# A message-passing layer on one core: waits, loads and node tiles re-ordered, and the transposes moved behind both pre-activations

**Trace summary.** How to read it: one execution, slowest core, us unless ns; L and a number is a source line. 1 busy time by engine, 2 the same in 40 slices (tenths; PEclk the granted TensorE clock), 3 DMA queues, 4 the chain that set the end, 5 groups by cost and what they waited for, 6 DMA issues and landing times.

```text
span 1312.6 us, 29704 instructions
## 1 busy us (share of the span) xinstructions
PE 1202.7 (92%) x6818; PEld 803.5 (61%) x6879; DVE 1086.1 (83%) x1959; ACT 718.1 (55%) x2101; POOL 703.0 (54%) x671
## 2 busy tenths in 40 slices
PE   4558999999974999999999999999999999969998
PEld 2225588888872555555555555555555555469997
DVE  7768899999984989989999989989899898824553
ACT  1134455555544666666666666666666666512232
POOL 0136367777777766666666666666666666300000
PEclk9779999999997999999999999999999999979999
DMA  7133433333324766667666676766766668765300
GB/s 215 53 94 113 116 107 123 122 124 117 121 85 133 213 194 195 193 193 197 196 194 194 191 199 196 195 193 190 201 195 193 196 195 172 146 184 166 96 21 27
DMA packets 120587, 204.97 MB, mean 156 GB/s; under 512 B 20381, under 2 KB 80788, under 8 KB 120538
## 3 DMA queue, kind: packets, MB, share of 16 engines
q0 software_dynamic: 44256, 142.09, 38.2%
q1 hardware_dynamic: 65606, 45.22, 12.4%
q10 hardware_dynamic: 10676, 17.05, 4.3%
HBM read 164.63 MB, written 39.52 MB: 156 GB/s over the span
## 4 chain that ended last, share of the span: by engine, by line
PE 71%; DVE 12%; DMA 6%; issue 5%; POOL 3%; ACT 1%; POOLq 1%; SPq 1%; DVEq 0%; ACTq 0%
PE ps L1111 16%; PE ps L1122 13%; PE ps L1070 8%; PE ps L1180 7%; PE ps L1113 7%; PE ps L1128 4%; DVE S L889 4%; PE ps L1126 4%; PE ps L1171 3%; PE ps L1100 3%; PE ps L1102 2%; PE ps L1048 1%; PE ps L1054 1%; PE ps L1058 1%; DMA mid<-B_dram,w_node 1%
## 5 line engine op out<-in xcount | busy, mean ns | idle before, releaser
L1111 PE MATMUL ps<-A,selT 125*128 x960 | 379.7, 477 | 3.1 <-ACT x_ring L631 1.0
L955 DVE TENSOR_TENSOR mid<-ps,mid 128x1024 f32<-128x1024 f32 x240 | 293.9, 1225 | 75.4 <-PE ps L1113 64.1
L499 POOL DMA_INDIRECT mid<-B_dram,w_node x240 | 232.2, 967 | 136.7 <-DVE hid_lo L962 92.8
L499 POOL DMA_INDIRECT mid<-B_dram,rec x240 | 233.7, 974 | 127.0 <-DVE hid_lo L962 76.4
L640 ACT ACTIVATE hid_hi<-mid 128x512 fp32r<-128x512 f32 x240 | 151.6, 632 | 231.0 <-DVE mid L955 231.0
L1122 PE MATMUL ps<-hid,sel 128*125 128x512 f32 x480 | 244.9, 591 | 0.0
L1111 PEld LDWEIGHTS ps<-A,selT 125*128 125x128 f32 x960 | 161.8, 191 | 128.5 <-issue 119.4
L485 POOL DMA_INDIRECT records<-mid,block_row x114 | 156.3, 1371 | 61.5 <-DVE mid L882 32.3
L1070 PE MATMUL ps<-tiles,S 125*128 125x208 bf16 x1690 | 155.3, 253 | 11.4 <-issue 8.7
L1113 PE MATMUL ps<-w_edge,eT 128*128 128x512 bf16 x420 | 164.7, 392 | 0.0
L947 DVE TENSOR_TENSOR S<-S,ps 125x512 f32 x240 | 163.1, 680 | 1.8 <-PE ps L1122 1.8
(11 more groups left out here) (201 smaller groups left out, 1683.4 us busy)
## 6 DMA issues: line engine op xcount, KB each, us to landing
rec<-records SPq DMA_DIRECT2D x120, 66.0 KB
w_node<-records SPq DMA_DIRECT2D x120, 66.0 KB
B_dram<-rec ACTq DMA_DIRECT2D x25, 250.0 KB
U_dram<-selb ACTq DMA_DIRECT2D x25, 250.0 KB
late<-U_dram SPq DMA_DIRECT2D x25, 250.0 KB
mid<-B_dram,rec POOLq DMA_INDIRECT x240, 3.8
mid<-B_dram,w_node POOLq DMA_INDIRECT x240, 3.8
mid<-in_edge_attr_dram SPq DMA_DIRECT2D x28, 117.2 KB
```

The costliest lines, as they stand in the source:

```text
L499: nc.gpsimd.indirect_dma_start(g[:, s % RING, u, :], None, B_dram[:, :], bass.IndirectOffsetOnAxis(ap=rec_i[s][:, u, 0:1], axis=0)).then_i ...
L955: v.tensor_tensor(g[:, s % RING, :, :], z_ps[s % 2], g[:, s % RING, :, :], ALU.add).then_inc(z_summed, 1)
L1111: mm(z_ps[b][:, u, :], selT[0:NP, b, u, :], A[:, ds(k, 1), n, :].rearrange("p t h -> p (t h)"), start=n == 0, stop=False)
```

**Starting point.**

| | before |
|---|---|
| time, median of 3 (lowest, highest) | 1314.34 us (1313.89, 1315.07) |
| profiled execution, its own time / span | 1314.22 us / 1312.6 us |
| granted TensorE clock, mean of the span | 0.973 |
| busy: PE / DVE / ACT / POOL | 92% / 83% / 55% / 54% |
| chain that ended last, by engine | PE 71%, DVE 12%, DMA 6%, issue 5%, POOL 3% |
| first sorting group's one-hots begin on DVE (L889) | 156.81 us |
| last sorting group's one-hots (L889) on DVE | 388.13 us |
| first pair's sum with the gathered rows (L955) | 416.14 us |
| first transpose of S in the last stage (L1163) | 1159.02 us |
| masking (L901) of two of the last groups begins, in the chain | 371.29 and 378.49 us |

**Task.**

```python
h = jnp.maximum(layernorm(x), 0.0)                    # 3125 nodes x 256
node_i, node_j = h[src], h[dst]                       # 53125 edges
msg_input = jnp.concatenate([node_i, node_j, edge_attr_16], axis=-1)
hid = jax.nn.relu(msg_input @ mW1 + mb1)              # 53125 x 512
aggregated = jax.ops.segment_sum(hid @ mW2 + mb2, src, num_segments=3125)
update_input = jnp.concatenate([h, aggregated], axis=-1)
u = jax.nn.relu(update_input @ uW1 + ub1)
out = x + h + u @ uW2 + ub2
```

**Patch.** Seven things move, and no arithmetic changes. (1) The 11 later node tiles are spread over all sorting groups, where they followed every second group. (2) The 25 zeroing DMAs of the last pairs are issued a few per node tile, where SP and GpSimd issued them all at tile 2; the tail-zeroing DMA goes behind the small weight copies. (3) The four count products on PE come ahead of PE's waits for the weights. (4) A memset of 5120 columns of S goes from GpSimd to VectorE. (5) The order of the x buffers and of some waits at the loop's start changes. (6) w_upd is loaded early in the pair loop, and w_out has a semaphore of its own, on which only the first output waits. (7) In the pair loop the transposes of pair j + 1 follow both `pre_relu` of pair j, where they stood between them.

```diff
     def tile_after(s):
-        t = FRONT + (s - 1) // 2
-        return t if s % 2 == 1 and t < NT else None
+        for t in range(FRONT, NT):
+            if s == NG - 1 - (NT - 1 - t) * (NG - 2) // (NT - 1 - FRONT):
+                return t
+        return None
...
-        x_t = x_more + [carve(NP, D), x_ring[0:NP, 0, :]]
+        x_t = [carve(NP, D), x_ring[0:NP, 0, :]] + x_more
...
             for t in range(FRONT):
                 turn_over(t)
                 if t == 2:
-                    zero_last_pairs(sp, 0, 0, ZSP)
+                    sp.wait_ge(last_pair_set, 1)
+                    sp.wait_ge(tail_zeroed, 16)
+                if t >= 2:
+                    for i in range(2 * (t - 2), min(2 * (t - 1), ZSP)):
+                        zero_last_pair(sp, 0, i)
...
-            over_pairs(sp, load_records)
-
-            sp.wait_ge(cnt_set, 1)
-            sp.dma_start(cnt_dram[:, :], cnt_sb).then_inc(cnt_stored, 16)
+            for j in range(LOADS):
+                load_records(j, j, 0)
+            sp.wait_ge(A_set, NT)
+            sp.wait_ge(B_set, NT)
             for b in range(2):
                 sp.wait_ge(upd_stored[b], 16 * (KH // 2))
             sp.dma_start(w_upd[:, :, :], upd_dram.rearrange("k p h -> p k h")).then_inc(upd_loaded, 16)
+            over_later_pairs(sp, load_records)
+
+            sp.wait_ge(cnt_set, 1)
+            sp.dma_start(cnt_dram[:, :], cnt_sb).then_inc(cnt_stored, 16)
             sp.wait_ge(transposed, NPAIR)
-            sp.dma_start(w_out, uW2.rearrange("(k p) h -> p k h", p=128)).then_inc(upd_loaded, 16)
+            sp.dma_start(w_out, uW2.rearrange("(k p) h -> p k h", p=128)).then_inc(out_loaded, 16)
...
                 if t == 2:
-                    zero_last_pairs(pool, 1, ZSP, NT)
+                    pool.wait_ge(last_pair_set, 1)
+                    pool.wait_ge(tail_zeroed, 16)
+                if t >= 2 and ZSP + t - 2 < NT:
+                    zero_last_pair(pool, 1, ZSP + t - 2)
...
-                if s == NG - 2:
-                    pool.wait_ge(masked_set, NG)
-                    pool.wait_ge(onehot_set, NG)
-                    for r in range(2):
-                        pool.wait_ge(xh_stored[r], 16 * (NT // 2 + 1 - r))
-                    gp.memset(S_flat[:, 2 * Q0:], 0.0).then_inc(S_zeroed, 1)
...
+            dve.wait_ge(masked_set, NG)
+            for r in range(2):
+                dve.wait_ge(xh_stored[r], 16 * ((NT - 1) // 2))
+            v.memset(S_flat[:, 2 * Q0:], 0.0).then_inc(S_zeroed, 1)
             finish_stage(NG - 2)
             finish_stage(NG - 1)
...
             pe.wait_ge(q_set, 1)
-            pe.wait_ge(w_loaded, 16 * (3 + KH))
-            pe.wait_ge(we_placed, 16 * (NSLOT + 3))
+            pe.wait_ge(cells_set, 1)
+            # the four count products, then_inc(cells_summed, 1)
...
-            pe.wait_ge(cells_set, 1)
-            # the four count products, then_inc(cells_summed, 1)
+            pe.wait_ge(w_loaded, 16 * (3 + KH))
+            pe.wait_ge(we_placed, 16 * (NSLOT + 3))
             transpose_h(0)
...
                 pre_relu(j, s, 0, k)
+                pre_relu(j, s, 1, k)
                 if not is_last(j, NPAIR - 1):
                     transposes(j + 1, (s + 1) % LOADS)
-                pre_relu(j, s, 1, k)
                 if not first:
                     sums(j - 1, (s - 1) % LOADS, 1)
                     sums(j - 1, (s - 1) % LOADS, 0)
...
-            pe.wait_ge(upd_loaded, 32)
+            pe.wait_ge(upd_loaded, 16)
...
             def output(t, r):
+                if isinstance(t, int) and t == 0:
+                    pe.wait_ge(out_loaded, 16)
```

More of the change, by code:

```diff
@@ L268, in gnn_layer_kernel @@
                                                          sem("pair_done"), sem("S_added"))
-        upd_loaded = sem("upd_loaded")
+        upd_loaded, out_loaded = sem("upd_loaded"), sem("out_loaded")
         late_loaded = [sem(f"late_loaded{b}") for b in range(2)]
@@ L308, in over_pairs, with over_later_pairs @@
                 step(j, j, 0)
+            over_later_pairs(eng, step)
+        def over_later_pairs(eng, step):
             with eng.Fori(0, (NPAIR - 2 * LOADS) // UNROLL) as i:
@@ L327, in gnn_layer_kernel, with zero_last_pair @@
         pair_v = records.rearrange("(j b) (h w) -> j (b h) w", b=PBLK, h=2)
[L329 to L334, removed]
+        def zero_last_pair(eng, share, i):
+            k = eng.value_load(last_pair[0:1, i:i + 1], min_val=0, max_val=NPAIR + NT - 1)
+            eng.dma_start(pair_v[ds(k, 1), :, :].rearrange("j p w -> p (j w)"), zero).then_inc(zeroed[share], 16)
         @block.sync
@@ L365, in _ @@
                 load_edges(s)
[L366 to L369, removed]
             for c in range(KH):
@@ L378, in _ @@
                 sp.dma_start(bias3[k:k + 1, :], we_b[k][DE:DE + 1, :]).then_inc(we_placed, 16)
+            sp.wait_ge(zero_set, 1)
+            sp.dma_start(pair_v[MIN_PAIRS:NPAIR, :, :].rearrange("j p w -> p j w"),
+                         zero.rearrange("p (o w) -> p o w", o=1).to_broadcast([128, NPAIR - MIN_PAIRS, 2 * REC])
+                         ).then_inc(tail_zeroed, 16)
             def turn_over(t):
@@ L641, in pair @@
                 a.activation(hid[:, s % 2, :], g[:, s % RING, 0, :], ACT.Relu).then_inc(hid_set, 1)
+            for r in range(2):
+                act.wait_ge(xh_stored[r], 16 * ((NT - 1) // 2))
+            evacuate(0, 0)
             act.wait_ge(B_stored, 16 * NT)
             act.wait_ge(U_stored, 16 * NT)
-            for r in range(2):
-                act.wait_ge(xh_stored[r], 16 * (NT // 2 + 1 - r))
-            evacuate(0, 0)
+            act.wait_ge(xh_stored[0], 16 * (NT // 2 + 1))
             over_pairs(act, pair)
@@ L918, in _ @@
             dve.wait_ge(we_placed, 16 * (NSLOT + 3))
-            dve.wait_ge(masked_set, NG)
             dve.wait_ge(tail_zeroed, 16)
@@ L1030, in _ @@
             pe.wait_ge(q_set, 1)
-            pe.wait_ge(w_loaded, 16 * (3 + KH))
-            pe.wait_ge(we_placed, 16 * (NSLOT + 3))
+            pe.wait_ge(cells_set, 1)
+            mm(ps[:, 4, 0:C0], onesb[0:NP, :], cells_b[:, 0:C0], start=True, stop=True)
+            mm(ps[:, 6, 0:C1], onesb[0:NP, :], cells_b[:, C0:], start=True, stop=True)
+            mm(ps[0:NP, 6, 256:256 + C1], before, cells_b[:, C0:], start=True, stop=True)
+            mm(ps[0:NP, 7, 0:C0], before, cells_b[:, 0:C0], start=True, stop=True).then_inc(cells_summed, 1)
             def transpose_h(t):
@@ L1089, in _ @@
                     node_part(tile_after(s))
[L1091 to L1095, removed]
             def transposes(j, s):
@@ L1139, in pair @@
                     sums(j - 1, (s - 1) % LOADS, 0)
+            pe.wait_ge(order_done, 1)
             transposes(0, 0)
+            pe.wait_ge(B_set, NT)
+            pe.wait_ge(U_set, NT)
+            pe.wait_ge(A_set, NT)
+            pe.wait_ge(A_lo_set, NT)
             over_pairs(pe, pair)
```

**Effect.** New time over old: 0.990, so faster.

The changed kernel takes 1301.37 us (median of 4 runs, 1299.64 to 1302.74), against 1314.12 us before on the same chip: a ratio of 0.990, 95% interval 0.9886 to 0.9915. It is 1% faster, and 22 us slower than predicted. The profiled execution took 1299.64 us, with a span of 1298.0 us.

The account below looks back on a forecast made before the run. The prediction took TensorE to bound the pair loop, over half of the span, and put the gain at the edges. Its terms, 7 + 12 + 5 + 4 + 8 - 1 = 35 us, gave 1279 us, range 1266 to 1295 us.

Parts of the forecast that it names:

- The front: 19 us forecast: Before the sort: VectorE's waits shrink, 7 us for count products behind weight waits, 12 us for x tiles behind zeroing DMAs.
- The sort: 5 us forecast: In the sort: node tiles spread over the groups fill TensorE's gaps, with one group of slack between engines; about 5 us.
- The memset and the loop's start: 3 us gain forecast: Ahead of the last scatters: memset into VectorE's idle wait, 4 us; early w_upd load slows gathers at loop start, minus 1.
- The loop: nothing forecast: Pair loop: TensorE holds it at about 3.0 us per pair, so moved transposes gain nothing, 6 us either way.
- The way to a slower kernel that the prediction named: Pair loop: later transposes put ScalarE's evacuation on TensorE's path, 0.2 us for each of 240 pairs, 48 us; slower 0.06.
- The last stage: 8 us forecast: Ahead of the last stage: the 8.25 us wait for w_out, queued behind w_upd, goes, as only the first output needs it.

**Why the prediction was wrong.**

The direction and the places of the gain were right. The size was not: 35 us forecast, 12.75 measured, and 1301 us lies outside the range of 1266 to 1295.

**The main cause of the outcome.** The kernel is faster by what the moved waits and loads gave at its edges, 10.7 us in the front and 6.7 us in the last stage by the trace; the transposes gave nothing. It is less fast than forecast above all because waits that the change itself made were put at nothing. The largest is a wait of 10.5 us for the last of the spread zeroing DMAs: with two of them per node tile on GpSimd in place of one, the front was 6.2 us shorter and the time fell from 0.990 to 0.983 of before's. By the trace the front falls 8.3 us short of the forecast, the stretch from the sort to the first sum 6.3, and the other three stages 5.8 together.

**The front: 19 us forecast, 10.7 measured.** The step was that VectorE's 7.4 us wait for the count products goes and 12 of its 18.9 us of waits for x tiles. Both went, more than counted: VectorE had its front work done 21.1 us earlier (135.7 against 156.8 us). What failed was ending the sum there. The first sorting group's one-hots overwrite the buffer that the zeroing DMAs read, so VectorE must wait for all of them, and spread over the tiles the last one leaves GpSimd at 141.59 us. In before GpSimd's last one left at 90.81 us, and VectorE did not wait. With the zeroing put back in blocks the x waits of 18.1 us returned and the front ended at 149.9 us: the spreading traded 18 us of one wait for 10.5 of another, and gained 3.8.

**The sort: 5 us forecast, 2.9 measured.** The step was that TensorE's node tiles set the pace of 17.2 us for two groups and that spread tiles fill its gaps. But it is VectorE's work that spans the sort. The windows before and after show it (us; PE, PEld, DVE, ACT, POOL busy, number; clock, DMA share, GB/s):

```profile
157.00:389.00 232.00, 220.57 (x1965) 186.83 (x1964) 228.97 (x599) 122.11 (x405) 171.49 (x128) 1.00 0.35 114
```

```profile
146.00:375.00 229.00, 206.41 (x1889) 179.02 (x1889) 225.82 (x598) 113.36 (x387) 165.98 (x125) 0.98 0.32 105
```

VectorE is idle for 3.03 us of the first window and 3.18 of the second, so no gap of it was filled. What shrank is the time that its instructions took, the one-hots most (150.7 to 148.4 us of busy time in the whole run). And over all eight kernels profiled, those with spread tiles took 228.4 to 231.0 us for the sort, those without 230.0 to 231.3: hardly any of the 2.9 us can be called the spreading's.

**The memset and the loop's start: 3 us gain forecast, 3.3 us loss measured.** The forecast was 4 us for the memset, since VectorE has an idle wait where it goes, less 1 us for the early load of w_upd. The memset gave nothing: with the tiles spread up to the last group it waits 3.65 us for the store of a late tile's x and then takes 4.33 us on the chain itself, and the first scatter behind it follows the last one-hots by 9.66 us, against 9.67 before. With the tiles after every second group again it follows by 7.15 us, so there the move is worth 2.5 us. The load cost more than counted: it runs beside the first gathers, whose landing grew from 3.56 to 6.41 us, and with the load issued earlier the first sum followed the first gather by 5.3 us in place of 7.8. But then the load slowed the last scatter by 1.4 us, unless the node tiles were done earlier too.

**The loop: nothing forecast, and so it was.** With the transposes moved alone, in the kernel before, the ratio is 0.9996 (0.9983 to 1.0009). TensorE's products fill the 3.00 us of a pair in either order, and VectorE's wait, which the order removed (64.1 to 6.2 us), was not on the path. The way to a slower kernel that the prediction named, ScalarE's copies on TensorE's path, did not come about: ScalarE now waits 74.7 us in 300 us for the transposes, in place of 92.6 us for VectorE, so it kept idle time. The changed kernel's own profile has a loop 2.4 us longer than before; six other kernels with the same order took 727.6 to 728.0 us, this one 731.3. Of the surplus some 1.3 us is there by the sixth pair's sum and 2.3 us come in the last fourteen pairs; its cause is open.

**The last stage: 8 us forecast, 6.7 measured.** The step was that only the first output needs w_out. The wait of 8.25 us for it went as said; the size was off by 1.3 us, since the chain then waits 5.87 us for the first late loads, which follow the store of the counts and which the sum had at nothing.

**The sum.** With two zeroing DMAs per tile, unspread tiles and the earlier load together, the ratio was 0.9818, some 11 us below the changed kernel's on before's 1314.1 us, and in the trace the first sum came 10.0 us earlier. So about half of the missing 22 us lay in the three losses named: the last zeroing DMA, the late tiles ahead of the memset, and the load beside the gathers. What is left lies mostly in the sort's 5 us, which no order of the tiles gave, in x waits that return with the denser zeroing (6.8 us), and in the counts' wait in the last stage.

**What to carry to other kernels.**

Spreading a block of transfers over a loop, as here, removes the waits behind the block and moves the end of the last transfer to the end of the loop; ask who waits for the last one, and price that wait before counting the gain. Parts of a change that each pay alone can meet on one resource: look for the latest thing that a moved operation now has to wait for, not the idle time that was in its new place before. In a loop where one engine's instructions stand back to back, a new order of them is worth only the bubbles that it closes.

**What was not expected of the hardware.**

A weight load showed only behind short products here: behind the four transposes (0.11 us a pair of them in the chain) the next product ends about 0.06 us late, whichever it is (0.52 against 0.46 us, 0.29 against 0.23 us), and behind a 512-column product it does not. The page "TensorE: Matmul & The Clock Gate" of the Trainium skill, section "Step-by-step: what each phase is for", says that the next weights load while the current product runs. The trace agrees behind the 512-column products; a load of 0.19 us (L1133 of the changed kernel) is longer than the last pair of transposes in front of it (0.11 us). That the 0.06 us is what is left of that load is inferred; no run isolates it.

GpSimd's adds beside a busy VectorE took up to five times their shortest time: in the front of the changed kernel thirteen of them (L472, 125x512) took 1.26 to 6.19 us. The longest began behind a VectorE instruction of 5.70 us and ended 1.1 us after it, which is about an add's own time:

```profile
88.88 5.70 DVE L834 TENSOR_TENSOR run_t<-run_t,hot_t 125x10625 f16<-125x10625 f16 x1
...
89.50 6.19 POOL L472 TENSOR_TENSOR A<-A 125x512 fp32r<-125x512 f32 x1 [0.57 <-ACT A L567]
```

The page "SBUF — State Buffer" of the Trainium skill, section "Who interferes with whom", says that VectorE and GpSimd share a pair of ports under an exclusive lock, and that a VectorE instruction with two SBUF inputs contends with a GpSimd instruction that reads SBUF; the stretched add agrees with it, and no run here isolates it. The stretched adds are not what made the last zeroing DMA late: from 100 us on GpSimd waited 1.57 to 3.42 us for A before every add.

The same holds the other way round in the sort. Eleven one-hot instructions of VectorE took 2.97 us, and eleven of the same form 5.66 us when GpSimd's adds for a node tile (170.50 to 172.46 us) fell beside them:

```profile
161.41 2.97 DVE L898 TENSOR_SCALAR S<-iotaq,S 125x512 bf16<-125x512 f16 x11
...
168.29 5.66 DVE L898 TENSOR_SCALAR S<-iotaq,S 125x512 bf16<-125x512 f16 x11
```

All one-hot instructions over 0.6 us (the median is 0.346) lie beside such adds: 21 of them with 32.1 us before, 18 with 28.6 us after, and none elsewhere in any of the six other profiles either. So here a node tile in the sort lengthens VectorE's work too, and not only TensorE's.
